# One program for attention and experts, with the expert weights split from head 14 on

**Profiler page.** How to read it: one execution, slowest core, us unless ns; L and a number is a source line. 1 busy time by engine, 2 the same in 40 slices (tenths; PEclk the granted TensorE clock), 3 DMA queues, 4 the chain that set the end, 5 groups by cost and what they waited for, 6 DMA issues and landing times. The chain is left out here.

```text
span 623.1 us, 10624 instructions
## 1 busy us (share of the span) xinstructions
PE 546.4 (88%) x3403; PEld 486.9 (78%) x3403; DVE 434.3 (70%) x1056; ACT 371.9 (60%) x836; POOL 345.1 (55%) x305
## 2 busy tenths in 40 slices
PE   6699999999999999999999999999998287399920
PEld 5588888989898989889898989898887255289920
DVE  3756767786877768676868686676875776846646
ACT  3565757575755657575657565565853454557744
POOL 3785574748475746656484758475420107436652
PEclk9989999999999999999999999999998787889975
DMA  7413131422223131313232321312120337745443
GB/s 227 102 34 94 35 77 43 102 71 58 60 69 77 34 94 35 77 34 95 61 79 57 76 71 40 77 35 61 43 27 1 104 95 221 209 114 177 154 136 116
DMA packets 62212, 52.53 MB, mean 84 GB/s; under 512 B 14048, under 2 KB 51952, under 8 KB 62160
## 3 DMA queue, kind: packets, MB, share of 16 engines
q1 hardware_dynamic: 59360, 45.43, 27.9%
q0 software_dynamic: 2256, 6.17, 2.8%
q10 hardware_dynamic: 544, 0.26, 0.2%
HBM read 23.76 MB, written 11.30 MB: 56 GB/s over the span
## 5 line engine op out<-in xcount | busy, mean ns | idle before, releaser
L355 POOL TENSOR_TENSOR swapped<-swapped,x_place 128x512 f32<-128x512 f32 x62 | 80.4, 1297 | 129.0 <-DMA swapped<-flat 129.0
L439 ACT ACTIVATE PT_diag<-turn 128x128 fp32r<-128x128 f32 (+3 forms) x128 | 55.7, 435 | 99.3 <-PE turn L689 98.0
L553 DVE TENSOR_TENSOR PT_diag<-turn,PT_diag 128x128 fp32r<-128x128 f32 (+3 forms) x128 | 62.1, 485 | 73.7 <-ACT PT_diag L439 73.7
L448 ACT ACTIVATE probs<-probs,neg_max 128x128 f32<-128x128 f32 (+7 forms) x128 | 99.3, 776 | 13.9 <-DVE neg_max L541 11.9
L541 DVE CUSTOM_DVE_ANT_0 probs<-S,mask 128x128 f32<-128x128 f32 (+7 forms) x128 | 96.0, 750 | 10.1 <-PE S L675 10.1
L689 PE MATMUL turn<-ident_a,probs 128*128 128x128 f32 x576 | 88.7, 277 | 6.4 <-ACT probs L448 6.3
L359 POOL TENSOR_TENSOR rotated<-rotated,swapped 128x512 f32<-128x512 f32 x62 | 82.7, 1334 | 9.3 <-POOL swapped L355 0.5
L689 PEld LDWEIGHTS turn<-ident_a,probs 128*128 128x128 f32 x576 | 69.5, 142 | 14.9 <-ACT probs L448 8.5
L672 PE MATMUL S<-KT,QT 128*128 128x128 f32 (+2 forms) x192 | 67.7, 354 | 1.3 <-DVE neg_max L541 1.1
L673 PE MATMUL S<-KT,QT 128*128 128x128 f32 (+2 forms) x192 | 64.6, 342 | 0.0
L675 PE MATMUL S<-KT,QT 128*128 128x128 f32 (+2 forms) x192 | 55.5, 343 | 0.0
(11 more groups left out here) (258 smaller groups left out, 1615.8 us busy)
## 6 DMA issues: line engine op xcount, KB each, us to landing
swapped<-flat SPq DMA_DIRECT2D x128, 128.0 KB, 2.4
x_rows<-rows_in SPq DMA_DIRECT2D x31, 128.0 KB, 2.1
rows_in<-zero_row SPq DMA_DIRECT2D x15, 256.0 KB, 3.1
raw_v<-L_attn_w_av SPq DMA_DIRECT2D x16, 128.0 KB, 2.4
raw_o<-L_attn_w_ao SPq DMA_DIRECT2D x16, 128.0 KB, 2.7
raw<-L_ffn_Wu SPq DMA_DIRECT2D x16, 128.0 KB, 2.4
raw<-L_ffn_Wg SPq DMA_DIRECT2D x16, 128.0 KB, 2.6
raw<-L_ffn_Wd SPq DMA_DIRECT2D x16, 128.0 KB, 2.9
```

The lines of the kernel that those rows point to most:

```text
L355: nc.gpsimd.tensor_tensor(swapped[slot][:], swapped[slot][:], sin[:, half * W:(half + 1) * W], ALU.mult).then_inc(sin_done, 1)
L439: nc.scalar.activation(out, turn_ps[k % 2][:, 0:n * P].rearrange("p (a b) -> p a b", a=n), ACT.Copy).then_inc(turn_hi, 1)
L448: nc.scalar.activation(probs[:, i % 4, 0:w], probs[:, i % 4, 0:w], ACT.Exp, scale=-1.0, bias=neg_max[:, i:i + 1], accum_out=row_sum[:, i:i ...
L553: nc.vector.tensor_tensor(turned_place(1, (i - 2) % NT, part)[0], turn_ps[k % 2][:, 0:n * P].rearrange("p (a b) -> p a b", a=n), hi.bitcas ...
```

**Timings so far.**

| | us |
|---|---|
| median of 3 runs (625.1 to 626.88) | 625.78 |
| the profiled execution's own time | 625.16 |
| its span | 623.1 |
| PE / DVE / ACT / POOL busy | 546.4 / 434.3 / 371.9 / 345.1 |
| POOL `rows_in` L983, share of the chain that ended last | 3% |

**Task.**

```
q, k, v = (einsum('btm,hmd->bthd', x, w) for w in (w_aq, w_ak, w_av))
q, k = rope(q), rope(k)
p = softmax(causal(einsum('bihd,bjhd->bhij', q, k) / 128))
r = einsum('bihd,hdm->bim', einsum('bhij,bjhd->bihd', p, v), w_ao)
x = layernorm(x + r)
logits = x @ router_w.T
top2 = top_k(logits + router_bias, 2)
share = softmax(logits) at top2, divided by its sum
y = sum over top2 of share * ((silu(x @ Wu[e]) * (x @ Wg[e])) @ Wd[e])
y += (silu(x @ Su) * (x @ Sg)) @ Sd
out = layernorm(x + y)
```

**Modification.** The two programs become one. `attention` only hands over its tensors, and `experts` holds both: the big expert buffers lie over addresses that attention has finished with, and `high_weights` waits for the readers of each such address. The weight blocks pass through three raw buffers. Their loads start in head 14 (`H - 2`), their upper parts are laid into ScalarE's steps of heads 14 and 15, and blocks 0 to 11 get their lower parts on GpSimd (`POOL_LOWS = 12`), blocks 12 to 17 on VectorE behind the places. The router's weights and bias are loaded in head 12 and turned in head 15; the constants of the routing are made in head 12. The statistics, roots and rows of the first half go ahead of the last output sums, and the logits and the choice are made by halves, with parts of the shared expert's up and gate products between. The softmax's shift moves behind the table of owners. The wait for the zeroed rows moves from SP to GpSimd. From the sums with the shared expert on, the two kernels do the same.

```diff
+HIGH_AT = {(H - 2, 4): 0, (H - 2, 5): 1, (H - 2, 7): 2, (H - 1, 0): 3, (H - 1, 1): 4, (H - 1, 2): 5,
+           (H - 1, 4): 6, (H - 1, 5): 7, (H - 1, 6): 8}
+LOW_AT = {(H - 2, 4): [0], (H - 2, 6): [1], (H - 1, 1): [4], (H - 1, 2): [5], (H - 1, 4): [6],
+          (H - 1, 5): [7], (H - 1, 6): [8]}
+POOL_LOWS = 12
...
     @block.sync, in step(f, p, fs, i):
+            if at == H - 4 and i == 0:
+                sp.dma_start(rw[:], router_w).then_inc(router_in, 16)
...
+            if at == H - 2 and i < 3:
+                load_weights(i)
+            if at == H - 2 and i == 7:
+                sp.wait_ge(parted, 1)
+                load_weights(3)
             if i in PROJECTED and at + 1 < H:
                 swap("qk".index(PROJECTED[i][0]), rotation_no(f, PROJECTED[i]))
+            if at == H - 2 and i == 7:
+                sp.wait_ge(parted, 2)
+                load_weights(4)
...
-        sp.wait_ge(rows_zeroed, 16 * (H + 1))
+        for i in range(5, NE):
+            sp.wait_ge(parted, i - 2)
+            load_weights(i)
...
     @block.gpsimd
+        def low_weights(i):
+            low(raw[i % 3][:], w_all[0][:, i], w_all[1][:, i], weights_hi, i + 1, parted)
...
+            if at == H - 2 and i == 7:
+                low_weights(2)
+                low_weights(3)
             if qk:
                 rotate(*qk)
...
+            for n in LOW_AT.get((at, i), ()):
+                low_weights(n)
...
         attend_walk(pool, step)
+        for i in range(9, POOL_LOWS):
+            low_weights(i)
+        pool.wait_ge(place_ready, 1)
+        pool.wait_ge(consts_f, 6)
+        pool.wait_ge(rows_zeroed, 16 * (H + 1))
...
     @block.scalar
+        def high_weights(i):
+            if i == 0:
+                act.wait_ge(values_full, 2 * (H - 2))
...
+            act.wait_ge(w_in[i % 3], 48 * (i // 3 + 1))
+            nc.scalar.activation(w_all[0][:, i], raw[i % 3][:], ACT.Copy).then_inc(weights_hi, 1)
...
+            if (at, i) in HIGH_AT:
+                high_weights(HIGH_AT[(at, i)])
...
+        nc.scalar.activation(warm[:, 0:1], row_sum[:, 0:1], ACT.Sqrt)
+        high_weights(9)
+        high_weights(10)
+        roots(0)
+        high_weights(11)
         high_out(H - 1, 1)
+        turned_high(0)
+        turned_high(1)
+        roots(1)
+        flat_copy(0)
+        nc.scalar.activation(warm[:, 1:2], row_sum[:, 1:2], ACT.Silu)
+        turned_high(2)
+        turned_high(3)
+        silu_of(0)
+        flat_copy(1)
+        high_weights(12)
+        high_weights(13)
+        silu_of(1)
+        hidden_of(0)
+        hidden_of(1)
+        high_weights(14)
+        high_weights(15)
+        for t in range(NT):
+            act.wait_ge(x1_ready, t + 1)
+            nc.scalar.activation(xa[1][:, t, 0:M], xa[0][:, t, 0:M], ACT.Copy).then_inc(x1_copied, 1)
+        high_weights(16)
+        high_weights(17)
+        silu_of(2)
+        silu_of(3)
...
     @block.vector
+        dve.wait_ge(o_added, 4 * H - 2)
+        statistics(0)
+        inverses(0, 0)
         low_out(H - 1, 1)
+        normed(0)
         dve.wait_ge(recip_ready, 2 * H)
         add_out(2, C_ps[:], 4 * H - 1)
         add_out(3, S_ps[0][:, W:T], 4 * H)
+        dve.wait_ge(o_added, 4 * H)
+        statistics(1)
+        turned_low(0)
+        turned_low(1)
+        inverses(1, 1)
+        normed(1)
+        turned_low(2)
+        turned_low(3)
...
+        choose(0)
+        choose(1)
+        gate(0)
+        dve.wait_ge(ranks_full, 1)
...
+        nc.vector.tensor_copy(place[:], place_f[:]).then_inc(place_ready, 1)
+        low_weights(12)
+        low_weights(13)
+        gate(1)
+        hidden_low(0)
+        hidden_low(1)
+        low_weights(14)
+        gate(2)
+        low_weights(15)
+        gate(3)
+        hidden_low(2)
+        hidden_low(3)
+        low_weights(16)
+        low_weights(17)
...
     @block.tensor
+            if at == H - 1 and i == 3:
+                chunk_read(4 * H)
+                pe.wait_ge(router_in, 32)
+                for c in range(MC):
+                    ins = pe.transpose(rw_ps[:, c * E:(c + 1) * E], rw[:, c * P:(c + 1) * P], ident[0:E, 0:E])
+                ins.then_inc(rw_turned, 1)
...
         project_out(2, C_ps[:], (H - 1) % 2)
         project_out(3, S_ps[0][:, W:T], (H - 1) % 2)
+        turned(0)
+        flat_logits_of(0)
+        up_of(0, 0)
+        logits_of(0)
+        turned(1)
+        up_of(0, 1)
         flat_logits_of(1)
+        logits_of(1)
+        pe.wait_ge(logits_taken, 4)
+        up_of(1, 0)
         pe.wait_ge(consts_f, 6)
-        pe.wait_ge(chosen_ready, 1)
+        pe.wait_ge(chosen_ready, 2)
```

More of the change, by code:

```diff
@@ L158, in o_at, with tile_walk, experts @@
     return PROJECTED_OUT[i], 4 * f - 3 + PROJECTED_OUT[i]
+FIRST = {}
 def attention(nc, ctx, x, wq, wk, wv, wo, cos_t, sin_t, rows_in, x_place, r_store):
+    FIRST.update(x=x, wq=wq, wk=wk, wv=wv, wo=wo, cos_t=cos_t, sin_t=sin_t, x_place=x_place, r_store=r_store)
+def tile_walk(eng, step):
+    for n in range(NTILE + 3):
+        step(0, n)
+def experts(nc, ctx, router_w, router_b, wu, wg, wd, su, sg, sd, rows_in, rows_out, xa, y, r_acc_, out):
+    x, wq, wk, wv, wo = (FIRST[k] for k in ("x", "wq", "wk", "wv", "wo"))
+    cos_t, sin_t, x_place, r_store = (FIRST[k] for k in ("cos_t", "sin_t", "x_place", "r_store"))
     def sb(name, shape, dt=F32):
@@ L168, in attention @@
     xT = [sb("xT_hi", [P, MC, T], F32R), sb("xT_lo", [P, MC, T], F32R)]
+    x1T = xT
     r_acc = r_store[:].rearrange("p c t -> p (c t)").rearrange("p (t m) -> p t m", m=M)
     cos, sin = x_place[:, 0:T], x_place[:, T:2 * T]
+    inner = xa[1][:].rearrange("p t m -> p (t m)")
+    flat = [inner[:, s * W:(s + 1) * W] for s in range(2)]
+    swapped = [inner[:, (2 + s) * W:(3 + s) * W] for s in range(2)]
     ident = sb("ident_a", [P, P])
[L172 to L188, removed]
+    raw = [sb(f"raw{s}", [P, RAW]) for s in range(3)]
+    ones = sb("ones", [P, P], BF16)
+    below = sb("below", [P, P], BF16)
+    rw = sb("rw", [E, M])
+    rwT = [sb(f"rwT{n}", [P, MC, E], F32R) for n in range(2)]
+    bias = sb("bias", [P, E])
+    iota_i = sb("iota_i", [P, E], I32)
+    tile_i = sb("tile_i", [1, NPACK], I32)
+    upto = sb("upto", [P, E, E])
+    chosen_b = sb("chosen_b", [P, NT + 1, E], BF16)
     zero_row = sb("zero_row", [P, M])
     spare = sb("spare", [P, NTILE], I32)
+    targets = spare
     neg_max = sb("neg_max", [P, NT])
@@ L193, in attention, with sa @@
     recip = sb("recip", [P, NT])
+    small = sb("small", [P, 8, NT])
+    stats = sb("stats", [P, NT, 6])
+    mean_var = sb("mean_var", [P, NT, 2])
+    warm = sb("warm", [P, 2])
+    with ExitStack() as early:
+        def sa(name, shape, dt=F32):
+            return early.enter_context(nc.sbuf_tensor(name, shape, dt))
+        V, QT, KT, w_qk, raw_qk = [[0, 0], [0, 0]], [[0, 0], [0, 0]], [[0, 0], [0, 0]], [[0, 0], [0, 0]], [0, 0]
+        for n in range(2):
+            V[n][0] = sa(f"V{n}0", [P, NT, 2 * D], F32R)
+        w_v = [sa(f"w_v{n}", [P, MC, 2, D], F32R) for n in range(2)]
+        raw_v = sa("raw_v", [P, MC, 2, D])
+        for s in range(2):
+            raw_qk[s] = sa(f"raw_qk{s}", [P, 2, MC, D])
+            for n in range(2):
+                w_qk[n][s] = sa(f"w_qk{n}{s}", [P, 2, MC, D], F32R)
+        for n in range(2):
+            QT[n][0] = sa(f"QT{n}0", [P, T], F32R)
+        for n in range(2):
+            KT[n][0] = sa(f"KT{n}0", [P, T], F32R)
+        rotated = [sa(f"rotated{s}", [P, W]) for s in range(4)]
+        for n in range(2):
+            QT[n][1] = sa(f"QT{n}1", [P, T], F32R)
+        for n in range(2):
+            KT[n][1] = sa(f"KT{n}1", [P, T], F32R)
+        probs = sa("probs", [P, 4, T])
+        PT_full = [sa(f"PT_full{n}", [P, GT, W], F32R) for n in range(2)]
+        mask = sa("mask", [P, T], BF16)
+        for n in range(2):
+            V[n][1] = sa(f"V{n}1", [P, NT, 2 * D], F32R)
+        PT_diag = [sa(f"PT_diag{n}", [P, GT, W], F32R) for n in range(2)]
+        OT = [sa(f"OT{n}", [P, T], F32R) for n in range(2)]
+        w_o = [[sa(f"w_o{n}{s}", [P, M], F32R) for s in range(2)] for n in range(2)]
+        raw_o = sa("raw_o", [P, M])
@@ new lines, in experts @@
+    weights = sb("weights", [P, NE, 2, RAW], F32R)
+    w_all = [weights[:, :, n] for n in range(2)]
+    x_rows = [sb(f"x_rows{s}", [P, M]) for s in range(4)]
+    out_rows = [sb(f"out_rows{s}", [P, M]) for s in range(4)]
+    xtT = [[sb(f"xtT{n}{s}", [P, M], F32R) for s in range(2)] for n in range(2)]
+    act_t = [sb(f"act_t{s}", [P, F]) for s in range(2)]
+    hT = [[sb(f"hT{n}{s}", [P, P], F32R) for s in range(2)] for n in range(2)]
+    top_f = sb("top_f", [P, NT, 8])
+    owner_f = sb("owner_f", [1, NPACK])
@@ new lines, in experts @@
+    tile_f = sb("tile_f", [1, NPACK])
+    packed_f = sb("packed_f", [1, NWORD])
+    packed = sb("packed", [1, NWORD], I32)
+    place_f = sb("place_f", [P, 2, NT])
+    place = sb("place", [P, 2, NT], U32)
+    share = sb("share", [P, 2, NT])
```

(273 more changed lines are left out.)

700 lines of the change are left out of this document (181 added, 519 removed).

**After the run.** About level: a run takes 0.45% less time than it did.

The changed kernel takes 623.12 us (median of 9, 619.47 to 624.69) against 625.78 us before (median of 9, 624.6 to 626.88). The ratio is 0.9955, with a 95% interval of 0.9935 to 0.9976: faster by 0.45%, 2.7 us. The execution that was profiled took 624.69 us, the slowest of the nine, so its trace shows less of the gain than the median has: its span is 622.9 us against 623.1.

The account below looks back on a forecast made before the run. Attention was taken as bound by TensorE up to the last scores, then one serial chain through the places to GpSimd's scatters. Net 6 + 1 - 3 = 4 us less, 621.8 us, 8 times in 10 between 616 and 627.5.

Parts of the forecast that it names:

- the routing: From last output sum to places: first half's rows made early, bias, router weights and table load removed; 6 us gained.
- the end of attention: Heads 14 and 15: work added on GpSimd and ScalarE costs 3 us in the net sum.
- a key rotation delayed on GpSimd: Last key rotation: two lower parts ahead of it, 3.9 us against a slack of 2.4 us, cost 1.5 us.
- ScalarE's upper parts waiting for loads: Heads 14 and 15: upper parts between the exponentials wait for loads through three slots, about 1.5 us more.
- VectorE's first-half work: Before the last output sums: statistics, roots and rows fit while VectorE waits for TensorE's last values.
- what the tile walk waited for: End of the serial chain: GpSimd's sixteen scatters set the end, the last landing at 541.28 us before.
- the last landing: Last scatter: fewer weight loads overlap the scatters, so its landing of 4.67 us may lose 1 us.
- The strongest way to a slower kernel: Head 15: each upper part holds up ScalarE's exponentials about 1.5 us, 9 us for six; 629 us, no separate chance.

**Why the prediction was right in its direction and size, and where its steps missed.**

The forecast was a gain of 4 us, 621.8 us; measured were 623.12 us against 625.78, a gain of 2.7 us. The time is the sum of a large loss and a large gain, and the forecast had both too small. That the sum came out close is luck.

**The main cause.** The change shortens the routing and the hand-over to the tile walk by 11.5 us in the profiled pair, and makes attention end 10.7 us later; at the start of the walk that leaves 0.8 us, where the medians are 2.7 us apart, and the profiled execution was the slowest of nine. Of those 10.7 us, about 8 are two delays that the change made by accident: with both taken away, by order alone, the kernel took 615.26 us, and the last output sum ended at 490.02 us instead of 498.01. On the side of the gain, the first half's rows, made ahead of the last output sums, decide: with them put back behind the sums the kernel took 625.72 us, as long as the kernel before.

**Right: the routing.** The forecast said that with the first half's rows made while VectorE waits for the last values, and the bias, router weights and square-root table taken ahead, the places come 6 us sooner after the last output sum. Measured: 21.2 us instead of 27.7, 6.5 us. The rows of the second half came 5.6 us after the sum, where the forecast had 6.2, and the stretch behind them was 15.6 us, where it had 15.5. With the first half put back behind the sums the stretch was 25.4 us and the time 625.72 us, so 4.2 of the 6.5 us come from the first half. The other 2.3 us go with what else changed there, the bias, the router weights and the table taken ahead among it; none of that was tried alone.

**Wrong: the end of attention.** The forecast gave it 3 us, 1.5 for a key rotation delayed on GpSimd and 1.5 for ScalarE's upper parts waiting for loads. It cost 10.7.
- The key rotation cost nothing: the lower part was done at 460.03 us and first read at 461.61. The forecast added 3.9 us of weight work to GpSimd in full, but it began at 451.49 us, where GpSimd had stood idle in the kernel before, and the rotation behind it began 2.4 us later than before (455.27 us against 452.91), as much as the slack.
- ScalarE waited 4.78 us for weight block 5 and ran its upper part, 0.84 us, before the next exponential, which began 6.7 us later than before. TensorE, idle for 5.34 us behind it, then ran at a granted clock of 0.50, and two exponentials later the delay was 8.6 us. The forecast had waits for loads at 1.5 us in all, from no row, and did not ask what stands ahead of the loads. The cause it missed was the store of the spare targets, 15.5 KB in 4-byte pieces, that SyncE issues just ahead: it landed after 8.5 us, and the weights behind it in 5.5 us instead of 2.6. With the store moved to head 13 the wait was gone, TensorE's clock stayed at 1.00 there, the last sum ended 5.0 us sooner, and the kernel took 619.1 us. The Trainium skill, "DMA: Bandwidth & Descriptors", section "Queues, rings and completion order", says that each DMA engine takes the descriptors of a ring in order; the 5.5 against 2.6 us agree.
- VectorE's first-half work was forecast to fit into its wait for TensorE, at no cost. It did not fit: two operations on 128x4 elements took 1.31 and 1.73 us, each until one of GpSimd's three subtractions of 1.80 us was over, and the last attention output's lower part came 1.7 us late behind them. TensorE then made the last output products at a granted clock of 0.50, which took 1.1 us more. With those three subtractions behind the rows the operations took 0.16 and 0.17 us, the clock was 1.00, the last sum came 2.7 us sooner after ScalarE's copy, and the kernel took 619.56 us. The Trainium skill, "SBUF — State Buffer", section "Who interferes with whom", says that a VectorE instruction with two SBUF inputs contends with a GpSimd instruction that reads SBUF, and that the port pair they share is an exclusive lock; the ends of the operations at 491.20 and 492.97 us, each just behind the end of a subtraction, agree.
- With both delays gone the last sum still came 490.02 - 487.32 = 2.7 us later than before. That is near the 3 us forecast, but not all of it lies in heads 14 and 15. By the exponentials, 0.4 us was there before head 12 in this pair of traces, and 0.8 us came within head 12, where the router's loads and the routing's constants are new and the forecast had no cost. About 1.5 us is left for what follows; its parts were not taken asunder.

**Wrong: what the tile walk waited for.** The forecast took the scatters for the last wait before the walk, and 1 us for their landing. In the trace before, the rows had landed at 543.36 us, but the last weight block got its lower part only at 544.26, and the walk began at 545.21. After, that block was done at 535.4 us and the walk began 0.05 us behind the rows. So taking the weights out of this stretch freed 1.8 us at the hand-over. Another 3.1 us came from the scatters (1.0) and the last landing (2.53 instead of 4.67 us, where the forecast had 1 us), 4.9 us in all. That the last load of weights was now issued at 524.87 us instead of 539.47 is the likely reason for the 3.1 us; it was not tried by itself. This gain, larger than forecast by 3.9 us, and the loss in attention, larger by 7.7 us, are errors of opposite sign; that they partly cancel is why the sum came out close.

**The strongest way to a slower kernel** was that each upper part of head 15 holds up the exponentials by 1.5 us. One held them up far longer, for a reason of its own. With the store moved, the upper parts followed their exponentials without a wait, and from tile 2 to tile 7 of head 15, with four upper parts between, the exponentials fell 1.6 us behind the kernel before.

**What to carry to other kernels.**

When work is moved into a stretch, look at what already stands in the queues there, and not only at the engines: here a small store in 4-byte pieces that had harmed nobody cost ScalarE a wait of 4.78 us once a load was issued behind it. When a wait ends within a microsecond of another, read both before naming the one that binds. And small VectorE operations on a critical chain want no long GpSimd subtractions beside them: here two that need 0.17 us alone took 3.0 us together. A wait of TensorE can cost more than its length: behind both of these it ran at half its clock.

**What was not expected of the hardware.**

- A store of 3968 elements of 4 bytes took 7.0 and 7.1 us to land in head 13 and 7.8 to 8.5 us in head 15. Right behind it in head 15, SyncE's next issue took 2.19 to 2.75 us; with the store moved, the same issue took 0.43 us.
- The cost of that store is not the same in each execution: ScalarE's wait behind it was 4.78, 3.31 and 3.39 us in the three traces that have it.
- TensorE's granted clock was 0.50 right after its waits of 5.34 and 3.12 us. Behind a wait of 1.48 us before the last output products, in the runs with GpSimd's subtractions moved, it was 1.00.
